# Eight-core fused gain and residual block: the third weight matrix is loaded into room of its own, and four engine queues are reordered

## The chip, the cores and the metric

The kernel runs on all 8 cores of one Trainium2 chip. Each core takes 16 of the 128 samples and no core waits for another. The metric is the device time of the slowest core, in microseconds. A core has TensorE (PE, matmuls), VectorE (DVE), ScalarE (ACT), GpSimd (POOL), SyncE (SP, which here only issues loads and stores) and 16 DMA engines. Each engine works through its own queue in order; semaphores tie the queues together.

## The reference

x has 128 samples of 1024 channels on 14 x 14 pixels, all float32.

```python
# layer 0
f = groupnorm(x)                                   # 32 groups
d2 = max(|f_s|^2 + |f_t|^2 - 2 f_s.f_t, 0)         # 196 x 196, per sample
D = sqrt(d2) * gauss_dist;  D = D / D.sum(axis=1)
M = D @ M0  (M0 = 1/196; repeated until it stands still)
x = x + M * f
# layer 1
h = bn((conv1x1(groupnorm(x), w1) + 1)**2)         # 1024 -> 256
h = bn((conv3x3(h, w2) + 1)**2)                    # 256 -> 256
h = bn((conv1x1(h, w3) + 1)**2)                    # 256 -> 1024
x = x + h + groupnorm(x)
```

## The kernel before

**Tiling.** A core's 16 samples form 8 pairs and 4 quads. `x_ring` holds four pairs (`SLOTS`), a slot for each pair; sample n is in slot n // 2 % 4. Every float32 operand of TensorE is split into a high part (rounded to the matmul type) and a low part (the rest), and a product is three matmuls: high x high, low x high, high x low. `f_room` holds the parts of a normalized sample; conv2's inputs use the same room, once conv1 has read it. The 3x3 convolution combines rows into four "points" (`points_of_rows`), so it takes 144 matmuls in a half of its outputs, for a quad.

**Stages.** For a sample: statistics on VectorE (`stat_pieces`, `moments_of`), a sum over the channels of a group on TensorE (`sum_group(0, pair)`), variance and root (`group_var`, `root_var`, `scale_of`), centring on ScalarE or VectorE (`center`), the high part on ScalarE (`f_hi_of`, L424) and the low part on VectorE (`f_lo_of`, L803). Then `gram` and `corner` on TensorE (L1116, L1123), `diag_of`, `copy_hl`, `add_rows`, `half_distances`, `root_d`, `damp`, `sum_rows`, `new_m`, `spread_m`, `gain_of`, and `x1_of` on VectorE (L759), which applies the gain; `square_of_x1` on ScalarE (L448) squares for the second normalization, whose sum is `sum_group(1, pair)`. Its f parts feed `conv1(q, i, m)` (quad, pair in it, half of the outputs; L1190 and L1195), `square1` (L467, L473) takes the result, VectorE and ScalarE make the points (L868 to L878, `points_hi_of` L479), then `conv2` (L1214), `square2`, `h2_hi_of`, `h2_lo_of`, `conv3` (L1233), `square3` (L515) and `add_last` (L910). GpSimd's `u_of` (L353) scales x for the residual.

**Order.** The queue of each engine is written out by hand. A prologue carries samples 0 to 3 to the start of conv1. Then `step(q)` runs for four quads: the rest of the convolutions of quad q, with the gain stage of the next quad (samples n = 4q + 4 to n + 3) put between its parts; the last step has none of that (`e` is false).

**Weights.** Raw w1 is loaded into `z` and `h1`. Raw w2 comes in two halves into the slots of pairs 2 and 3, raw w3 into the slot of pair 3 once the copies of w2's second half are over. For each piece ScalarE writes a high part (`w2_hi_of` L526, `w3_hi_of` L533) and its negative (`w2_neg_of` L529, `w3_neg_of` L537), and GpSimd starts an accumulating DMA that adds the whole weight to the negative, which leaves the low part (`w2_lo_of` L372, `w3_lo_of` L380). The first points of conv2 are written into `z`, where sums of w2 lie until then, and read rows of `h1` whose edges `zero_edges` clears. SyncE's queue around it is:

```python
sp.wait_ge(w2_hi, 2 * PT)
sp.wait_ge(w2_neg, 2 * PT)
sp.wait_ge(w2_lo[1][1], 16)
sp.dma_start(w3_raw, weights[:, W1 + W2:]).then_inc(w3_loaded, 16)
sp.wait_ge(w3_hi, 1)
sp.wait_ge(w3_neg, 1)
load(6)
load(7)
```

## Time and profile before

| | |
|---|---|
| time, median of 3 runs | 378.75 us (378.29 to 378.89) |
| the profiled execution | 378.55 us |
| its span, slowest core (core 7) | 376.7 us; the cores take 373.3 to 376.7 us |
| busy: PE, PEld, DVE, ACT, POOL | 320.8, 315.0, 296.0, 252.3, 152.7 us |
| mean granted TensorE clock, core 7 | 0.950 of full speed |
| chain that ended last | PE 74%, ACT 10%, DVE 9%, DMA 4% |

The span runs from the first to the last instruction of the slowest core. Times in the views are microseconds from its start. A timeline row gives start, length, engine, line, operation, output and inputs, and in brackets how long the engine had been idle and what released it; lengths of neighbouring rows overlap a little, as an instruction starts before the record of the last one ends. The granted clock is TensorE's, as a share of 2.4 GHz; 0.5 is its lower level, 1.2 GHz.

### The profile page before, as it was taken

What the parts mean: (1) busy time and instruction counts of PE and PEld (TensorE: products, weight loads), DVE (VectorE), ACT (ScalarE), POOL (GpSimd) and SP (SyncE); (2) the same over time, 40 slices, a digit from 0 to 9 for tenths busy, and PEclk for the clock granted to TensorE, in tenths of its full rate; (3) what the DMA queues carried; (4) which work ended last, traced back from release to release, by engine and by line L of the source; (5) the groups of instructions that cost most, each with busy time, mean ns of one, the idle gap of its engine ahead of it and who ended that gap; (6) DMA issues with size and microseconds to landing.
All of it is one profiled execution on the core that took longest, in us unless ns stands there. A gap on an engine that the chain in (4) does not pass through costs nothing.

```text
span 376.7 us, 5504 instructions; the slowest of 8 cores (373.3 to 376.7 us)
## 1 busy us (share of the span) xinstructions
PE 320.8 (85%) x1904; PEld 315.0 (84%) x1904; DVE 296.0 (79%) x691; ACT 252.3 (67%) x399; POOL 152.7 (41%) x169
## 2 busy tenths in 40 slices
PE   0174854976999899999998999989998999899895
PEld 0164744976999799999998999989997999899895
DVE  2799788919778899899979999989789998453264
ACT  1479779678369977559398865775699776524453
POOL 0003202049940279993000599770002997910000
PEclk9995765996999999999999999999999999999999
DMA  7967887137000003670000023940000233000035
GB/s 178 321 235 112 161 201 145 49 106 241 1 2 0 2 29 145 224 280 8 2 1 0 3 85 100 328 173 0 2 0 0 86 126 134 1 2 0 0 140 203
DMA packets 10251, 36.03 MB, mean 96 GB/s; under 512 B 1008, under 2 KB 2416, under 8 KB 9584
## 3 DMA queue, kind: packets, MB, share of 16 engines
q1 hardware_dynamic: 8784, 30.44, 23.2%
q0 software_dynamic: 1440, 5.24, 7.8%
q8 instruction: 15, 0.25, 0.3%
q14 instruction: 12, 0.10, 0.1%
HBM read 21.26 MB, written 12.85 MB: 91 GB/s over the span
## 4 chain that ended last, share of the span: by engine, by line
PE 74%; ACT 10%; DVE 9%; DMA 4%; issue 2%; SPq 1%; ACTq 0%; DVEq 0%
PE conv_ps L1214 28%; PE conv_ps L1233 16%; PE conv_ps L1190 8%; PE gram_ps L1116 6%; PE corner_ps L1123 4%; PE conv_ps L1195 4%; ACT f_room L424 3%; PE gram_ps L1130 3%; DVE f_room L803 2%; DMA x_ring<-x 2%; PE gram_ps L1132 2%; DMA x_ring<-weights 2%; ACT h L467 1%; ACT h L473 1%; DVE pieces L739 1%
## 5 line engine op out<-in xcount | busy, mean ns | idle before, releaser
L353 POOL TENSOR_SCALAR x_ring<-x_ring,u_scale,u_shift 128x196 f32<-128x196 f32 x128 | 128.1, 1016 | 12.2 <-DVE f_room L803 11.9
L1214 PE MATMUL conv_ps<-f_room,w 128*128 128x364 f32 (+1 forms) x576 | 108.1, 343 | 8.7 <-DVE f_room L878 8.7
L1214 PEld LDWEIGHTS conv_ps<-f_room,w 128*128 128x128 f32 x576 | 100.6, 193 | 9.2 <-issue 9.2
L1233 PE MATMUL conv_ps<-h_parts,w 128*128 128x392 f32 x384 | 75.5, 345 | 1.4 <-DVE h_parts L903 1.4
L1233 PEld LDWEIGHTS conv_ps<-h_parts,w 128*128 128x128 f32 x384 | 67.3, 188 | 1.8 <-DVE h_parts L903 1.8
L803 DVE SCALAR_TENSOR_TENSOR f_room<-x_ring,scale,f_room 128x1568 fp32r<-128x1568 f32 (+1 forms) x36 | 59.3, 1667 | 4.5 <-ACT f_room L424 4.5
L424 ACT ACTIVATE f_room<-x_ring,scale 128x1568 fp32r<-128x1568 f32 (+1 forms) x36 | 51.5, 1454 | 7.0 <-DVE scale L789 6.4
L1190 PE MATMUL conv_ps<-f_room,w 128*128 128x392 f32 x256 | 50.4, 350 | 0.0
L1190 PEld LDWEIGHTS conv_ps<-f_room,w 128*128 128x128 f32 x256 | 47.3, 193 | 0.0
L910 DVE SCALAR_TENSOR_TENSOR x_ring<-z,bn_scale,x_ring 128x392 f32<-128x392 f32 x64 | 37.8, 630 | 6.4 <-ACT z L515 6.3
L340 POOL TENSOR_TENSOR u_scale<-scale,ones 128x2 f32<-128x2 f32 x8 | 3.8, 478 | 94.9 <-DVE scale L789 94.5
L1116 PE MATMUL gram_ps<-f_room 128*128 128x392 f32 x128 | 28.8, 371 | 14.9 <-DVE f_room L803 14.3
L515 ACT ACTIVATE z<-conv_ps 128x392 f32<-128x392 f32 x64 | 30.7, 494 | 15.1 <-PE conv_ps L1233 14.6
L1116 PEld LDWEIGHTS gram_ps<-f_room 128*128 128x128 f32 x128 | 24.3, 205 | 16.8 <-issue 16.1
L739 DVE BATCH_NORM_STATS2 pieces<-x_ring 128x6 f32<-128x392 f32 x64 | 32.0, 554 | 7.7 <-DMA x_ring<-x 7.7
L759 DVE CUSTOM_DVE_ANT_1 x_ring<-x_ring,gain 128x1568 f32<-128x1568 f32 x16 | 28.3, 1782 | 0.6 <-ACT gain L456 0.5
L1195 PE MATMUL conv_ps<-f_room,w 128*128 128x392 f32 x128 | 25.5, 341 | 0.0
L448 ACT ACTIVATE f_room<-x_ring 128x1568 fp32r<-128x1568 f32 x16 | 24.2, 1513 | 0.5
L413 ACT ACTIVATE x_ring<-x_ring,neg_mean 128x1568 f32<-128x1568 f32 x15 | 23.9, 1593 | 0.0
L1174 PEld LDWEIGHTS stat_ps<-moments,const 128*128 128x128 f32 x32 | 5.9, 203 | 20.8 <-issue 12.9
L1195 PEld LDWEIGHTS conv_ps<-f_room,w 128*128 128x128 f32 x128 | 23.0, 188 | 0.0
L1174 PE MATMUL stat_ps<-moments,const 128*128 128x4 f32 x32 | 5.2, 232 | 20.3 <-DVE moments L751 15.4
(122 smaller groups left out, 467.1 us busy)
## 6 DMA issues: line engine op xcount, KB each, us to landing
x_ring<-x SPq DMA_DIRECT2D x14, 784.0 KB, 7.9
out<-x_ring SPq DMA_DIRECT2D x14, 784.0 KB, 4.0
x_ring<-weights SPq DMA_DIRECT2D x2, 1152.0 KB, 16.9
w<-weights POOLq DMA_DIRECT2D x2, 1024.0 KB, 11.0
x_ring<-x SPq DMA_DIRECT2D x4, 392.0 KB, 6.6
out<-x_ring SPq DMA_DIRECT2D x4, 392.0 KB, 2.6
w<-weights POOLq DMA_DIRECT2D x4, 384.0 KB, 6.3
x_ring<-weights SPq DMA_DIRECT2D x1, 1024.0 KB, 5.9
```

Source lines behind the costliest of these rows:

```text
L353: last = nc.gpsimd.tensor_scalar(at[:, j], at[:, j], u_scale[:, n % 2:n % 2 + 1], u_shift[:, n % 2, j:j + 1], ALU.mult, ALU.add)
L424: nc.scalar.activation(f_of(n, 0)[:, js], x_ring[:, n // 2 % SLOTS, n % 2, js], ACT.Identity, scale=scale[norm][:, n // 2 % SLOTS, n % 2:n ...
L515: nc.scalar.activation(z[:, j % ZB], conv_ps[bank][:, 0:2 * S], ACT.Square, bias=1.0).then_inc(emptied[bank], 1)
L739: last = nc.vector.bn_stats(pieces[:, s, a, :], row[:, a])
L759: nc.vector.tensor_tensor_reduce(out=at, in0=at, in1=gain[:, s].unsqueeze(1).to_broadcast([P, CJ, S]), scale=1.0, scalar=0.0, op0=ALU.mult ...
L803: nc.vector.scalar_tensor_tensor(f_of(n, 1)[:, js], x_ring[:, slot, s, js], scale[norm][:, slot, s:s + 1], f_of(n, 0)[:, js].bitcast(F32), ...
L910: nc.vector.scalar_tensor_tensor(at, z[:, j % ZB].rearrange("p (s n) -> p s n", s=2), bn_scale[:, BN_LAST + j:BN_LAST + j + 1], at, ALU.mu ...
L1116: nc.tensor.matmul(gram_ps[s][:, 0:2 * S], f[:, c, 0, 0:P], f[:, c].rearrange("p a n -> p (a n)"), start=c == 0, stop=False, skip_group_ch ...
L1190: nc.tensor.matmul(conv_ps[bank][:, 0:2 * S], w1[:, w, j * MID + m * P:j * MID + (m + 1) * P], fb[0][:, :, j], start=(j == 0 and w == 0), ...
L1195: last = nc.tensor.matmul(conv_ps[bank][:, 0:2 * S], w1[:, 0, j * MID + m * P:j * MID + (m + 1) * P], fb[1][:, :, j], start=False, stop=(j ...
L1214: last = nc.tensor.matmul(to, w2[:, w, i, k, dx * MID + m * P:dx * MID + (m + 1) * P], points_of(q, k, f)[:, i, :, GROUP * (left + dx - 1) ...
L1233: last = nc.tensor.matmul(conv_ps[bank][:, 0:2 * S], w3[:, w, (k * CJ + j) * P:(k * CJ + j + 1) * P], h2_parts[:, f, k, 2 * (pair % 2):2 * ...
```

## The change

Raw w3 gets room of its own: its first 512 columns in the part of `h1` that raw w1 doesn't use, the other 1536 in a new tile `w3_room`. SyncE loads both right behind raw w2, and samples 6 and 7 no longer wait for w3's copies. ScalarE makes the high part and the negative in two parts, each with its own semaphore. The orders of all four compute queues are new, in the prologue and in the step.

```diff
+        w3_room = sb("w3_room", [P, W3 - 2 * MID])
...
-        w3_raw = slots[1][:, 0:W3]
+        W3_CUT = 2 * MID
+        w3_raw = [(h1_all[:, 4 * MID:4 * MID + W3_CUT], slice(0, W3_CUT)), (w3_room[:, :], slice(W3_CUT, W3))]
...
                 sp.dma_start(slots[k][:, 0:W2 // MC], weights[:, at:at + W2 // MC]).then_inc(w2_loaded[k], 16)
+            for (raw, at), loaded in zip(w3_raw, w3_loaded):
+                sp.dma_start(raw, weights[:, W1 + W2 + at.start:W1 + W2 + at.stop]).then_inc(loaded, 16)
             sp.wait_ge(w2_hi, PT)
...
             sp.wait_ge(w2_lo[1][1], 16)
-            sp.dma_start(w3_raw, weights[:, W1 + W2:]).then_inc(w3_loaded, 16)
-            sp.wait_ge(w3_hi, 1)
-            sp.wait_ge(w3_neg, 1)
             load(6)
             load(7)
```

GpSimd's prologue:

```diff
             w2_lo_of(2, 0)
             w2_lo_of(3, 0)
+            w2_lo_of(0, 0)
             w1_lo_of()
-            w2_lo_of(0, 0)
             w2_lo_of(1, 0)
             w2_lo_of(2, 1)
             w2_lo_of(3, 1)
             w2_lo_of(0, 1)
+            w2_lo_of(1, 1)
             zero_edges()
-            w2_lo_of(1, 1)
-            w3_lo_of()
             u_terms_of(0)
             u_of(0)
+            w3_lo_of()
             u_of(1)
```

ScalarE: `square1` of the first quad also waits for `w3_hi[0]` and `w3_neg[0]`; `w3_hi_of(part)` and `w3_neg_of(part)` copy one part. The end of its prologue (the earlier part is reordered too):

```diff
+            f_hi_of(1, 0, 0)
             root_d(3)
-            gain_of(2)
-            f_hi_of(1, 0, 0)
             f_hi_of(1, 1, 0)
             f_hi_of(1, 0, 1)
-            w2_neg_of(0, 1)
-            w2_neg_of(1, 1)
+            gain_of(2)
+            f_hi_of(1, 1, 1)
+            w3_hi_of(0)
             gain_of(3)
-            f_hi_of(1, 1, 1)
+            w2_neg_of(2, 1)
             square_of_x1(2)
             square_of_x1(3)
+            w2_neg_of(3, 1)
+            bn_root()
             w2_hi_of(2, 1)
             root_var(1, 1)
+            w2_neg_of(0, 1)
             w2_hi_of(3, 1)
             w2_hi_of(0, 1)
             f_hi_of(1, 2)
             f_hi_of(1, 3)
             square1(0, 0, 0)
+            w2_neg_of(1, 1)
+            w3_neg_of(1)
+            w3_hi_of(1)
+            square1(0, 0, 1)
             w2_hi_of(1, 1)
-            w3_neg_of()
-            square1(0, 0, 1)
-            w3_hi_of()
```

`w3_neg_of(0)` stands ahead of `gain_of(1)`. VectorE's prologue now reads, from `f_lo_of(0, 1, 0)` on: the four `stat_pieces` of samples 2 and 3, `diag_of(0)`, `moments_of(1)`, `f_lo_of(0, 1, 1)`, `group_var(0, 1)`, `center(0, 2)`, `half_distances(0)`, `w2_outer_of(0)`, `scale_of(0, 1)`, `damp(0)`, `w2_outer_of(1)`, `diag_of(1)`, `new_m(0)`, `f_lo_of(0, 2)`, `w2_sums_of(0)`, `half_distances(1)`, `x1_of(0)`, `damp(1)`, `diag_of(2)`, `new_m(1)`, `f_lo_of(0, 3)`, `x1_of(1)`; further down:

```diff
             scale_of(1, 0)
+            center(1, 1)
             half_distances(3)
             new_m(2)
-            center(1, 1)
+            f_lo_of(1, 0, 0)
             damp(3)
+            f_lo_of(1, 1, 0)
+            new_m(3)
             x1_of(2)
-            new_m(3)
-            f_lo_of(1, 0, 0)
-            f_lo_of(1, 1, 0)
             x1_of(3)
             f_lo_of(1, 0, 1)
             f_lo_of(1, 1, 1)
             group_var(1, 1)
             center(1, 2)
             scale_of(1, 1)
+            batchnorm()
             center(1, 3)
-            batchnorm()
```

VectorE's step:

```diff
                     moments_of(b + 1)
+                    group_var(0, b + 1)
                 points_of_rows(q, 0, 0)
                 points_of_rows(q, 0, 1)
                 points_lo_of(q, 0, 0)
                 if e:
-                    group_var(0, b + 1)
+                    scale_of(0, b + 1)
                 points_lo_of(q, 0, 1)
                 points_of_rows(q, 1, 0)
                 if e:
-                    scale_of(0, b + 1)
+                    f_lo_of(0, n)
                 points_lo_of(q, 1, 0)
+                if e:
+                    stat_pieces(n + 2, range(0, 2))
+                    f_lo_of(0, n + 1)
                 points_of_rows(q, 1, 1)
...
                 rows_of(q, 0, 1)
                 if e:
+                    half_distances(n + 1)
+                    new_m(n)
                     stat_pieces(n + 3, range(2, 4))
+                    damp(n + 1)
                     moments_of(b + 2)
```

TensorE's prologue takes `sum_group(0, 1)` and `add_rows(0)` ahead of `gram(1)`, and `spread_m(0)` ahead of `add_rows(1)`. Its step:

```diff
                 conv1(q, 1, 0)
+                if e:
+                    sum_group(0, b + 1)
                 conv1(q, 1, 1)
-                if e:
-                    sum_group(0, b + 1)
                 conv2(q, 0, 0, [0])
                 conv2(q, 0, 1, [0])
                 conv2(q, 0, 2, [0])
                 conv2(q, 0, 3, [0])
+                if e:
+                    gram(n)
                 conv2(q, 0, 0, [1])
-                if e:
-                    gram(n)
-                conv2(q, 0, 1, [1])
                 if e:
                     corner(n)
                     gram(n + 1)
+                conv2(q, 0, 1, [1])
+                if e:
+                    add_rows(n)
                 conv2(q, 0, 2, [1])
...
                 if e:
                     gram(n + 2)
+                    corner(n + 2)
+                    gram(n + 3)
                 conv3(a, 0, [1])
                 if e:
-                    corner(n + 2)
+                    add_rows(n + 2)
                 conv3(a, 1, [1])
-                if e:
-                    gram(n + 3)
-                    add_rows(n + 2)
                 conv3(a, 2, [1])
+                if e:
+                    corner(n + 3)
                 conv3(a, 3, [1])
-                if e:
-                    corner(n + 3)
```

## Rows read from the trace of the kernel before

**Rows 1.** which stretches the time lies in: busy time of each engine by stretch.
```profile
core 7: us, PE busy (x) PEld busy (x) DVE busy (x) ACT busy (x) POOL busy (x), PEclk, DMA share, GB/s
0.00:63.48 63.48, 27.16 (x140) 24.98 (x141) 48.20 (x131) 43.08 (x71) 9.48 (x16) 0.78 0.81 200
63.48:87.96 24.48, 18.96 (x100) 18.90 (x100) 15.84 (x39) 15.96 (x18) 7.63 (x12) 0.92 0.36 92
87.96:170.03 82.07, 79.29 (x476) 78.40 (x477) 72.13 (x168) 57.67 (x94) 56.85 (x64) 0.96 0.27 98
170.03:249.43 79.40, 76.63 (x477) 75.75 (x477) 71.67 (x168) 57.67 (x94) 38.24 (x39) 1.00 0.21 73
```

**Rows 2.** the chain of waits in order of time: start, length, what.
```profile
71.15 0.74 ACT w L526
71.91 5.89 DMA x_ring<-weights
77.82 1.92 ACT w L537
...
81.29 1.79 ACT w L533
83.08 0.75 ACT h L467
...
87.96 10.59 PE conv_ps L1214 x45
...
170.03 7.94 PE conv_ps L1214 x45
```

**Rows 3.** timeline of TensorE ahead of the first conv2: start, length, instruction, [idle before].
```profile
63.04 0.59 PE L1174 MATMUL stat_ps<-moments,const 128*128 128x4 f32 x2 [4.89 <-ACT f_room L448]
...
77.84 3.05 PE L1190 MATMUL conv_ps<-f_room,w 128*128 128x392 f32 x16
...
87.96 8.37 PE L1214 MATMUL conv_ps<-f_room,w 128*128 128x392 f32 x32 [5.52 <-DVE f_room L878]
```

**Rows 4.** timeline of TensorE in an undisturbed step.
```profile
164.41 3.04 PE L1190 MATMUL conv_ps<-f_room,w 128*128 128x392 f32 x16
...
170.03 7.94 PE L1214 MATMUL conv_ps<-f_room,w 128*128 128x392 f32 x45 [1.03 <-DVE f_room L878]
...
203.47 2.30 PE L1233 MATMUL conv_ps<-h_parts,w 128*128 128x392 f32 x12
207.41 1.67 PE L1116 MATMUL gram_ps<-f_room 128*128 128x392 f32 x8 [1.63 <-DVE f_room L803]
```

**Rows 5.** timeline of ScalarE ahead of the first conv2.
```profile
61.38 1.51 ACT L448 ACTIVATE f_room<-x_ring 128x1568 fp32r<-128x1568 f32 x1
```

**Rows 6.** timeline of VectorE ahead of the first conv2.
```profile
58.96 1.79 DVE L759 CUSTOM_DVE_ANT_1 x_ring<-x_ring,gain 128x1568 f32<-128x1568 f32 x1
```

**Rows 7.** DMA issues of the first 40 us: size of one, us to landing.
```profile
w<-weights POOLq DMA_DIRECT2D x1, 1024.0 KB, 12.2
...
x_ring<-x SPq DMA_DIRECT2D x2, 784.0 KB, 12.2
```

**Rows 8.** timeline of GpSimd: the accumulating load of w3.
```profile
80.14 0.87 POOL L380 DMA_DIRECT2D w<-weights  x1 [19.80 <-ACT w L537]
```

**Rows 9.** timeline of ScalarE in the same step as rows 4.
```profile
203.76 1.62 ACT L424 ACTIVATE f_room<-x_ring,scale 128x1568 fp32r<-128x1568 f32 x1 [0.18 <-PE conv_ps L1214]
```

**Rows 10.** timeline of VectorE in the same step as rows 4.
```profile
165.35 0.45 DVE L751 TENSOR_SCALAR moments<-moments 128x1 f32<-128x1 f32 x2
166.31 0.73 DVE L868 TENSOR_TENSOR z<-h 128x392 f32<-128x392 f32 x1 [0.51 <-ACT h L473]
...
175.68 1.85 DVE L803 SCALAR_TENSOR_TENSOR f_room<-x_ring,scale,f_room 128x1568 fp32r<-128x1568 f32 x1
```

**Rows 11.** timeline of SyncE: the load of samples 6 and 7.
```profile
83.11 0.85 SPq L270 DMA_DIRECT2D x_ring<-x  x2
```

**Rows 12.** busy time of each engine around the load of samples 6 and 7.
```profile
92.00:96.00 4.00, 4.00 (x21) 4.00 (x20) 4.00 (x6) 4.00 (x4) 4.00 (x3) 0.78 0.04 16
```

More of the change, by code:

```diff
@@ L181, in build @@
         stored = [[sem(f"stored{h}_{i}") for i in range(SLOTS)] for h in range(2)]
-        w1_loaded, w3_loaded = sem("w1_loaded"), sem("w3_loaded")
+        w1_loaded = sem("w1_loaded")
+        w3_loaded, w3_hi, w3_neg = ([sem(f"w3_{what}{part}") for part in range(2)] for what in ("loaded", "hi", "neg"))
         w2_loaded = [sem(f"w2_loaded{k}") for k in range(MC)]
@@ L378, in w3_lo_of @@
             def w3_lo_of():
-                pool.wait_ge(w3_neg, 1)
+                for done in w3_neg:
+                    pool.wait_ge(done, 1)
                 nc.gpsimd.dma_start(w3[:, 1], weights[:, W1 + W2:], accum_op=ALU.add).then_inc(w3_lo, 16)
@@ L549, in step @@
                 square1(q, 1, 0)
+                if e:
+                    root_var(0, b + 1)
                 points_hi_of(q, 0, 0)
+                if e:
+                    center(0, n)
                 points_hi_of(q, 0, 1)
@@ L650, in _ @@
             w1_neg_of()
+            w1_hi_of()
             copy_hl(0)
-            w1_hi_of()
+            w2_hi_of(2, 0)
+            center(0, 3)
+            root_var(0, 1)
             root_d(0)
-            w2_hi_of(2, 0)
+            w2_neg_of(2, 0)
+            f_hi_of(0, 2)
             copy_hl(1)
-            w2_neg_of(2, 0)
+            f_hi_of(0, 3)
+            gain_of(0)
             w2_neg_of(3, 0)
-            root_var(0, 1)
-            center(0, 3)
-            gain_of(0)
             w2_hi_of(3, 0)
-            f_hi_of(0, 2)
+            w2_hi_of(0, 0)
             root_d(1)
-            square_of_x1(0)
-            f_hi_of(0, 3)
             w2_neg_of(0, 0)
-            w2_hi_of(0, 0)
-            gain_of(1)
-            w2_neg_of(1, 0)
-            bn_root()
             w2_hi_of(1, 0)
             copy_hl(2)
-            w2_neg_of(2, 1)
+            w3_neg_of(0)
+            gain_of(1)
+            square_of_x1(0)
+            w2_neg_of(1, 0)
             square_of_x1(1)
             root_d(2)
-            w2_neg_of(3, 1)
             copy_hl(3)
@@ L996, in step @@
                 if e:
-                    half_distances(n + 3)
                     new_m(n + 2)
@@ L1001, in step @@
                 if e:
+                    half_distances(n + 3)
+                    f_lo_of(1, n + 1)
                     damp(n + 3)
                 add_last(a, 6)
+                add_last(a, 7)
                 if e:
@@ L1044, in _ @@
             moments_of(0)
+            batchnorm_eps()
+            eyes()
             group_var(0, 0)
-            eyes()
-            batchnorm_eps()
+            center(0, 1)
             scale_of(0, 0)
-            center(0, 1)
             f_lo_of(0, 0, 0)
@@ L1052, in _ @@
             f_lo_of(0, 1, 0)
-            f_lo_of(0, 1, 1)
             stat_pieces(2, range(0, 2))
-            diag_of(0)
             stat_pieces(2, range(2, 4))
             stat_pieces(3, range(0, 2))
+            stat_pieces(3, range(2, 4))
+            diag_of(0)
+            moments_of(1)
+            f_lo_of(0, 1, 1)
+            group_var(0, 1)
+            center(0, 2)
             half_distances(0)
-            stat_pieces(3, range(2, 4))
+            w2_outer_of(0)
+            scale_of(0, 1)
+            damp(0)
+            w2_outer_of(1)
             diag_of(1)
-            damp(0)
-            moments_of(1)
-            w2_outer_of(0)
-            group_var(0, 1)
             new_m(0)
-            scale_of(0, 1)
+            f_lo_of(0, 2)
+            w2_sums_of(0)
             half_distances(1)
-            center(0, 2)
             x1_of(0)
-            f_lo_of(0, 2)
             damp(1)
-            w2_sums_of(0)
+            diag_of(2)
             new_m(1)
             f_lo_of(0, 3)
-            diag_of(2)
             x1_of(1)
-            w2_outer_of(1)
             half_distances(2)
@@ L1224, in conv3 @@
                 if pair == 0 and j == 0 and 0 in inputs:
-                    pe.wait_ge(w3_hi, 1)
+                    for done in w3_hi:
+                        pe.wait_ge(done, 1)
                     pe.wait_ge(w3_lo, 16)
@@ L1247, in step @@
                 conv1(q, 1, 0)
[L1248 removed]
                 if e:
                     sum_group(0, b + 1)
+                conv1(q, 1, 1)
                 conv2(q, 0, 0, [0])
@@ L1330, in _ @@
             corner(0)
+            sum_group(0, 1)
+            add_rows(0)
             gram(1)
-            add_rows(0)
             corner(1)
-            sum_group(0, 1)
             sum_rows(0)
+            spread_m(0)
             add_rows(1)
-            spread_m(0)
             gram(2)
+            corner(2)
             sum_rows(1)
-            corner(2)
             spread_m(1)
+            add_rows(2)
             gram(3)
-            add_rows(2)
             corner(3)
```

111 lines of the change are left out of this document (51 added, 60 removed).

## The prediction

> **What bounds the kernel now.** I first cut the span at the starts of the four 3x3 convolutions (one for each group of four samples, conv2 in the code), since TensorE does the same work between two of them [rows 1]. The view gives 63.48 us to the first conv1, 24.48 us from there to the first conv2, then 82.07 us for the first step and 79.40 us for the second; the third and the last follow the second. TensorE is busy for 76.6 of 79.4 us of a step, so a step is TensorE's work and 2.8 us of gaps. The 87.96 us before are another matter: TensorE is busy in half of them, and chains of small operations over four samples set the pace. What can be gained lies there.
>
> Second, the chain of waits ahead of the first conv2 [rows 2]. It runs through the load of the raw w3, 5.89 us, issued at 71.91 us because its place is the slot of samples 6 and 7, which raw w2 fills until the last copy of w2. ScalarE sits behind it in its queue: its negated copy (1.92 us) stands before `square1(0,0,1)`, its plain copy (1.79 us to the next) before `square1(0,1,0)`, and only that square, at 83.08 us, lets conv2 begin 4.88 us later. TensorE had the sums for that square ready at 78.0 us, just after the fourth conv1 had started at 77.84 us [rows 3]. The reader is to see that ScalarE is 5.1 us late, that TensorE then sits idle for 5.52 us [rows 3], and what follows: the granted clock is 0.96 in that step and 1.00 in the next [rows 1], and the same 45 matmuls of conv2 take 10.59 us in it against 7.94 us later [rows 2], 2.65 us more. This is the whole difference of 82.07 and 79.40 us.
>
> **The change part by part.** The profiled execution took 378.55 us, of which 376.70 us are span and 1.85 us lie around it; the median of the three times is 0.2 us above it. The sum is made against 378.55.
>
> *The w3 load.* It joins the loads at the start, behind w2, and no copy waits for it after 41 us, where the first new one stands. The same megabyte takes 5.89 us alone [rows 2], and raw w2, ahead of it in the queue, is in use from 27 us on, so it is there some 10 us early. The cut needs two more activations. A copy of 768 columns takes 0.74 us in the chain and the one of 2048 columns 1.79 [rows 2], so 0.11 us of each is fixed, and four pieces cost 0.2 us more than two.
>
> *From the first conv1 to the first conv2.* Three conv1 take 14.36 us (63.48 to 77.84 us). ScalarE has, from the end of `square_of_x1(3)` to `square1(0,1,0)`: seven copies of w2 of 768 columns (0.74 us each [rows 2]), two f_hi of 1.5 us, two squares with their affine of 1.7 us, both copies of the large part of w3 (2 x 1.37 us), two small roots (0.2 us), and about 0.4 us of waiting for `center(1,3)`, which now stands behind `batchnorm`. That makes 14.9 us, and TensorE needs 0.5 us to start conv1 plus 14.36 us. It is a tie within 0.2 us. From the start of the fourth conv1 to conv2 it is then 5.04 us (0.16 us to the square, 4.88 us from there [rows 2]) to 5.62 us (an undisturbed step: 164.41 to 170.03 us [rows 4]); I take 5.25. So 24.48 becomes 19.6 us: **-4.9 us**, with ends at -5.2 and, if ScalarE is up to 2 us late, -3.0.
>
> *The clock.* TensorE would sit idle for under 1 us ahead of conv2, as in the undisturbed step, where 1.03 us of idling left conv2 at 7.94 us [rows 4]. That is **-2.65 us**. It is all or most of it; the other end is 0, if the gap stays long.
>
> *Up to the first conv1.* The gate is `sum_group(1,1)` at 63.04 us, which waits for `square_of_x1(3)` (61.38 to 62.89 us) [rows 3, 5]; that waits for `x1_of(3)`, at 58.96 us [rows 6]. I walked the new queues of the four engines against each other with the durations of the old trace. The sum of the second pair is taken some 3 us sooner, as the statistics of samples 2 and 3 stand before `diag_of(0)` and `f_lo_of(0,1,1)`; half of it is lost again as gram(1) then starts after an idle stretch and `x1_of(0)` stands behind w2's sums. `new_m(3)` no longer stands behind `x1_of(2)`, so `gain_of(3)` is ready at 57.3 us, `x1_of(3)` starts at 57.4 and the square ends at 61.2 us. That is **-1.6 us**. Some sixty waits were placed by hand, so the ends are -3.5 and +1.0 us. The w1 low part is added later, behind three loads of w2, at about 39.6 us; it takes 12.2 us [rows 7] and is needed at 61.8 us. GpSimd's `w3_lo_of` waits behind `u_of(0)` and goes out near 79 us, as now (80.14 us [rows 8]), needed when conv3 starts, over 30 us later.
>
> *The step's orders.* They remove no gap: TensorE's two of an undisturbed step are 1.03 us ahead of conv2 and 1.63 us ahead of gram(n+2) [rows 4]. The second hangs on a chain that stays: conv2's end frees the room of the points, f_hi (203.76 us [rows 9]), f_lo, gram. The changed order adds one wait: `sum_group(0,b+1)` now stands ahead of `conv1(q,1,1)`. The moments that it needs end at 165.80 us, while the fourth conv1 starts at 164.41 us now [rows 4, 10]. TensorE waits 1.4 us with the fourth conv1 queued behind; VectorE then runs four small operations of `group_var` before `points_of_rows`, which start near 167.0 us instead of 166.31 us [rows 10]. Part of this lies in the old gap, so conv2 moves by 0.65 us. It applies in two steps (the first has its moments ready, the last has no statistics): **+1.3 us**, ends 0 and +2.6. Inside a step I find two new waits, 0.45 us at `sum_group(0,b+2)`, behind `stat_pieces` and `damp(n+1)`, and 0.4 us at `corner(n+3)`, which wants `half_distances(n+2)` and has two pieces of conv3 less ahead of it. Both are about as small as the error of the walk, so I take 0.5 us for a step of the three: **+1.5 us**, ends 0 and +2.6.
>
> The sum is -1.6 - 4.9 - 2.65 + 1.3 + 1.5 = -6.35 us, which gives **372.2 us**.
>
> *A rule to weigh.* Samples 6 and 7 would now be loaded at about 77 us, when the last low part of w2 has landed, and not at 83.11 us [rows 11]; by 92 us the load and that of w3 were over [rows 12]. The Trainium skill, DMA: Bandwidth & Descriptors, section SWDGE vs HWDGE vs iDMA, says that the queues written by GpSimd and by SyncE are served in turn inside each DMA engine. By it the added load of w3, starting 2 us after, would take half the engines from samples 6 and 7; this rival is priced below from rows.
>
> **The rivals.** (a) *ScalarE stays late.* It is at a tie in my walk; 2 us of delay (by a copy, or `center(1,3)`) make TensorE's gap 3 us and more, and part of the clock's 2.65 us is lost as well, 1.9 us say. For it speaks that the same copies must still be done; against it that no load is waited for. 372.2 + 2 + 1.9 gives 376.1 us.
>
> (b) *The steps hold.* None of the new waits shows, and the prologue gains up to its end of -3.5: 378.55 - 4.9 - 2.65 less 1.6 to 3.0 us gives 369.4 to 368.0; I take 369.0 us. For it speaks that the walk puts each wait under 0.7 us.
>
> (c) *The steps lose more than the start gains*, the slower side. The place is `gram(n)`, which TensorE now reaches 1.5 us sooner in conv2, with f_lo(n) needed as early. In the old step f_lo(n) runs from 175.68 to 177.53 us [rows 10], and the part of conv2 ahead of `gram(n)` ends at 177.97 us [rows 4], 0.4 us later. If VectorE has it no sooner, each step stalls by 1.1 us, and with 1.3 us at the boundary and 0.85 us inside that is 3.25 us a step. It decides from 3.05 us a step, a third of the 9.15 us that the start gains. 378.55 - 9.15 + 9.75 gives 379.2 us. Against it: in the new order f_lo(n) stands ahead of two pieces of work that it stood behind.
>
> (d) *Samples 6 and 7 late.* Issued near 77.5 us, they land by 89.7 us if they take the 12.2 us that a load of their size took in the first burst [rows 7]; `stat_pieces(6)` would want them near 88.7 us. VectorE waits 1 us with f_lo(n+1) behind: 373.2 us.
>
> (e) *The load of w3 is not the cause*: something else that ends last (a low part of w2, the zeroed edges, now behind `w2_lo_of(1,1)`) holds the first points as long. I place these near 73 us against 78 us for the square, so this is unlikely; with only the 1.6 us and 2.8 us lost in steps it gives 379.75, and without those losses 377.0 us, which I take.
>
> **How the numbers follow.** The forecast, 370.5 to 374.5 us, has 0.55; (a) 0.12; (b) 0.16; (c) 0.05; (d) 0.07; (e) 0.05. The likeliest is 372.2 us. The range of 8 in 10 leaves out the outer part of (b) and all above (a)'s value: 368.8 to 376.4 us. A measurement of this kernel can tell 0.2%, 0.8 us, from no change. Slower by more is (c) and a little of (e): 0.06. Within 0.2%: the rest of (e) that lies above 378.0: 0.02. Faster: 0.92.
>
> **What would show it.** Right: no load stands in the chain of waits after 60 us; `square1(0,1,0)` starts within 0.5 us of the third conv1's end; the gap ahead of the first conv2 is under 1.5 us and its 45 matmuls take about 8 us; first conv1 near 61.8 us, first conv2 near 81.4 us. The three full steps take about 80.5, 80.5 and 79.9 us. For (a) ScalarE's queue ends last there; for (b) steps of 79.4 us; for (c) steps over 82 us with waits for f_lo; for (d) VectorE waiting for x once, in the first step. The forecast is wrong if the walk of the first 60 us missed a wait, since that part is the least certain, or if the other cores, whose spans differ by 3.4 us, don't follow the slowest.

## The result and the profile after

The changed kernel took **381.89 us** (median of 4, 381.81 to 382.65) against 378.65 us (median of 4) for the kernel before, run beside it: a ratio of 1.0085, 95% interval 1.0061 to 1.0109. The forecast was 372.2 us, with a range of 368.8 to 376.4 us: wrong in sign and outside the range. One thing has to be said ahead of the rows: in some executions, of either kernel, the granted clock of a pair of cores (0 and 1, 2 and 3, 4 and 5 or 6 and 7) drops to 0.81, for about 160 us in the four traces that show it; I call this a *long fall*, and an execution without one undisturbed, and the result above has one in each of its executions of the changed kernel and in none of the kernel before.

The view of the cores, changed kernel, profiled execution (381.81 us):

```profile
core 0: 365.0 us, clock 0.972
core 1: 365.9 us, clock 0.965
core 2: 380.0 us, clock 0.888
core 3: 379.8 us, clock 0.887
core 4: 366.0 us, clock 0.971
core 5: 364.7 us, clock 0.965
core 6: 379.7 us, clock 0.888
core 7: 379.5 us, clock 0.887
```

Four cores needed 365 to 366 us, which is 10 us less than the 373.3 to 376.7 us of the kernel before; four needed 380 us, and the slowest core sets the time. The slices of the page (40 equal ones, granted clock of core 2 in tenths) show it at once:

```profile
PEclk9997956999999888888888888888889999999999
```

The table of busy time by stretch measures it. Core 2:

```profile
core 2: us, PE busy (x) PEld busy (x) DVE busy (x) ACT busy (x) POOL busy (x), PEclk, DMA share, GB/s
80.00:120.00 40.00, 38.37 (x245) 37.75 (x245) 34.81 (x86) 31.50 (x46) 19.10 (x25) 1.00 0.18 44
120.00:160.00 40.00, 40.00 (x221) 39.87 (x220) 33.55 (x79) 24.48 (x47) 27.30 (x36) 0.82 0.46 162
160.00:200.00 40.00, 40.00 (x229) 39.79 (x229) 30.75 (x81) 27.46 (x41) 0.00 (x0) 0.81 0.00 1
280.00:320.00 40.00, 38.37 (x238) 37.84 (x238) 36.32 (x83) 30.09 (x54) 25.14 (x22) 1.00 0.21 82
```

And core 0 of the same execution:

```profile
core 0: us, PE busy (x) PEld busy (x) DVE busy (x) ACT busy (x) POOL busy (x), PEclk, DMA share, GB/s
120.00:160.00 40.00, 39.24 (x238) 38.44 (x237) 37.09 (x87) 27.08 (x51) 34.10 (x36) 1.00 0.46 162
160.00:200.00 40.00, 38.37 (x246) 37.74 (x245) 35.00 (x86) 31.46 (x47) 2.43 (x3) 1.00 0.00 1
```

Same program, same stretch, the same 162 GB/s: at 0.81 TensorE is busy all 40 us and starts 229 matmuls instead of 246. The level lies between the two of the clock, 1.2 and 2.4 GHz (0.81 of 2.4 is 1.94 GHz). On core 2 it begins near 121.6 us, in mid-step, after TensorE has worked without a gap since 116.96 us, and ends near 281 us. Core 0 came back from the same gap at 116.94 us and kept its clock, so the order and the timing of the instructions alone don't decide it. By the spans it costs 380.0 - 365.4 (the mean of the other four cores) = 14.6 us, more than the 10 us that the change gave those four.

The rule of the Trainium skill that bears on it (TensorE: Matmul & The Clock Gate, section Seeing it yourself) is a limiter of peak current that takes a whole die to 13/16 of the clock soon after a third core of it starts dense matmuls, holds it while the load lasts, and is not tripped by zeros. The level agrees (0.81); the reach and the length don't: here pairs fall, and the load goes on when the clock returns. By the rule all four cores of a die would lose the clock alike, which the spans of cores 0 and 2 contradict. Elsewhere the reach does fit: on the chip called C below, each of the four executions with a long fall has all four cores of one die slowed, to 383 to 398 us.

**Where the clock holds**, the rows of before have their answers in a later execution of the changed kernel (run e13 below, 366.1 us of span). By stretch, cut at the starts of conv1 and conv2, as rows 1, core 2:

```profile
0.00:60.23 60.23, 26.79 (x141) 24.97 (x141) 47.65 (x131) 41.86 (x69) 5.71 (x11) 0.83 0.79 206
60.23:80.95 20.72, 19.17 (x99) 18.87 (x100) 18.17 (x43) 17.59 (x22) 13.35 (x22) 0.92 0.58 114
80.95:160.15 79.20, 76.81 (x477) 75.36 (x477) 71.76 (x168) 57.75 (x94) 53.80 (x61) 1.00 0.33 104
```

63.48, 24.48 and 82.07 us [rows 1] have become 60.23, 20.72 and 79.20 us, and the granted clock of the first step is 1.00 instead of 0.96. TensorE's timeline, answering to rows 3 and 4:

```profile
59.78 0.59 PE L1185 MATMUL stat_ps<-moments,const 128*128 128x4 f32 x2 [4.45 <-ACT f_room L451]
...
74.84 3.13 PE L1201 MATMUL conv_ps<-f_room,w 128*128 128x392 f32 x16
77.81 1.59 PE L1206 MATMUL conv_ps<-f_room,w 128*128 128x392 f32 x8
80.95 4.35 PE L1225 MATMUL conv_ps<-f_room,w 128*128 128x392 f32 x24 [1.55 <-DVE f_room L887]
...
118.11 1.67 PE L1127 MATMUL gram_ps<-f_room 128*128 128x392 f32 x8 [1.63 <-DVE f_room L812]
...
155.18 0.38 PE L1185 MATMUL stat_ps<-moments,const 128*128 128x4 f32 x2 [0.62 <-DVE moments L760]
155.43 3.15 PE L1201 MATMUL conv_ps<-f_room,w 128*128 128x392 f32 x16
158.41 1.59 PE L1206 MATMUL conv_ps<-f_room,w 128*128 128x392 f32 x8
160.15 2.14 PE L1225 MATMUL conv_ps<-f_room,w 128*128 128x392 f32 x11
```

The gap ahead of the first conv2 is 1.55 us where it was 5.52 us [rows 3]. The one at `gram(n+2)` stays at 1.63 us. The wait for the moments is there, 0.62 us long, and the gap ahead of conv2 of the second step has gone. TensorE waits for nothing else in the first step. ScalarE's timeline, answering to rows 2 and 5:

```profile
58.12 1.51 ACT L451 ACTIVATE f_room<-x_ring 128x1568 fp32r<-128x1568 f32 x1
...
69.26 1.47 ACT L544 ACTIVATE w<-w_room 128x1536 fp32r<-128x1536 f32 x1
70.63 1.47 ACT L539 ACTIVATE w<-w_room 128x1536 fp32r<-128x1536 f32 x1
...
74.90 0.88 ACT L472 ACTIVATE h<-conv_ps 128x392 f32<-128x392 f32 x1 [0.53 <-PE conv_ps L1206]
```

No load stands between these, and the last line is `square1(0,1,0)`: ScalarE had been waiting 0.53 us for TensorE instead of coming 5.1 us after it. VectorE's timeline (the first line answers to rows 6, the last to rows 10):

```profile
55.82 1.79 DVE L768 CUSTOM_DVE_ANT_1 x_ring<-x_ring,gain 128x1568 f32<-128x1568 f32 x1
...
76.59 1.36 DVE L877 TENSOR_TENSOR z<-h 128x392 f32<-128x392 f32 x1 [0.26 <-ACT h L478]
77.88 0.86 DVE L878 TENSOR_TENSOR z<-h 128x392 f32<-128x392 f32 x1
...
83.47 0.57 DVE L877 TENSOR_TENSOR z<-h 128x392 f32<-128x392 f32 x1 [0.55 <-ACT h L478]
83.95 0.56 DVE L878 TENSOR_TENSOR z<-h 128x392 f32<-128x392 f32 x1
...
154.67 0.45 DVE L760 TENSOR_SCALAR moments<-moments 128x1 f32<-128x1 f32 x2
```

GpSimd's (the second line answers to rows 8):

```profile
71.77 3.95 POOL L355 TENSOR_SCALAR x_ring<-x_ring,u_scale,u_shift 128x196 f32<-128x196 f32 x8
75.65 0.77 POOL L383 DMA_DIRECT2D w<-weights  x1
76.30 7.00 POOL L355 TENSOR_SCALAR x_ring<-x_ring,u_scale,u_shift 128x196 f32<-128x196 f32 x8
```

And the stretch of the loads of w3 and of samples 6 and 7, by 4 us, answering to rows 11 and 12:

```profile
80.00:84.00 4.00, 3.05 (x18) 3.08 (x19) 3.05 (x8) 3.97 (x5) 3.83 (x5) 1.00 0.99 269
84.00:88.00 4.00, 4.00 (x25) 4.00 (x24) 3.56 (x5) 3.97 (x4) 3.82 (x5) 1.00 0.95 217
88.00:92.00 4.00, 4.00 (x27) 3.97 (x26) 3.79 (x6) 0.88 (x2) 4.00 (x4) 1.00 0.00 0
```

Both loads were over by 88 us, and nothing waited for them.

### The profile page after: what moved, and what is told of

Read it like the earlier page. It is cut to its first block, busy times and chain, and to the rows that moved or that the text cites. A ratio compares the mean times of both kernels' runs of the same rounds, so it can differ in the third digit from the quotient of the medians.

```text
span 380.0 us, 5508 instructions; the slowest of 8 cores (364.7 to 380.0 us)
## 1 busy us (share of the span) xinstructions
PE 335.6 (88%) x1904; PEld 329.5 (87%) x1904; DVE 294.0 (77%) x691; ACT 254.3 (67%) x401; POOL 133.6 (35%) x169
## 4 chain that ended last, share of the span: by engine, by line
PE 77%; DVE 11%; ACT 6%; DMA 2%; issue 2%; SPq 1%; ACTq 0%; DVEq 0%
PE conv_ps L1225 28%; PE conv_ps L1245 17%; PE conv_ps L1201 12%; PE conv_ps L1206 6%; PE gram_ps L1127 5%; DVE f_room L812 4%; PE corner_ps L1134 3%; DMA x_ring<-x 2%; PE gram_ps L1141 2%; ACT f_room L427 2%; PE gram_ps L1143 1%; DVE pieces L748 1%; ACT f_room L451 1%; ACT x_ring L416 1%; PE stat_ps L1185 1%
## 5 line engine op out<-in xcount | busy, mean ns | idle before, releaser
L355 POOL TENSOR_SCALAR x_ring<-x_ring,u_scale,u_shift 128x196 f32<-128x196 f32 x128 | 110.9, 885 | 20.1 <-DVE f_room L812 19.8
L1225 PE MATMUL conv_ps<-f_room,w 128*128 128x364 f32 (+1 forms) x576 | 111.0, 350 | 1.9 <-DVE f_room L887 1.9
L1225 PEld LDWEIGHTS conv_ps<-f_room,w 128*128 128x128 f32 x576 | 103.5, 202 | 2.8 <-issue 2.5
L1245 PE MATMUL conv_ps<-h_parts,w 128*128 128x392 f32 x384 | 79.2, 360 | 1.4 <-DVE h_parts L912 1.4
L1245 PEld LDWEIGHTS conv_ps<-h_parts,w 128*128 128x128 f32 x384 | 71.5, 202 | 1.8 <-DVE h_parts L912 1.8
L1201 PE MATMUL conv_ps<-f_room,w 128*128 128x392 f32 x256 | 54.6, 371 | 0.0
L1201 PEld LDWEIGHTS conv_ps<-f_room,w 128*128 128x128 f32 x256 | 50.8, 212 | 0.0
L342 POOL TENSOR_TENSOR u_scale<-scale,ones 128x2 f32<-128x2 f32 x8 | 8.7, 1084 | 118.6 <-DVE scale L798 118.4
L1127 PE MATMUL gram_ps<-f_room 128*128 128x392 f32 x128 | 30.8, 392 | 9.8 <-DVE f_room L812 9.7
L1127 PEld LDWEIGHTS gram_ps<-f_room 128*128 128x128 f32 x128 | 26.3, 223 | 11.1 <-issue 10.7
L1206 PE MATMUL conv_ps<-f_room,w 128*128 128x392 f32 x128 | 27.0, 357 | 0.0
L484 ACT ACTIVATE f_room<-z 128x784 fp32r<-128x784 f32 x16 | 13.7, 854 | 17.0 <-DVE z L881 10.9
L1206 PEld LDWEIGHTS conv_ps<-f_room,w 128*128 128x128 f32 x128 | 24.7, 205 | 0.0
```

The costliest lines, as they stand in the source:

```text
L355: last = nc.gpsimd.tensor_scalar(at[:, j], at[:, j], u_scale[:, n % 2:n % 2 + 1], u_shift[:, n % 2, j:j + 1], ALU.mult, ALU.add)
L1127: nc.tensor.matmul(gram_ps[s][:, 0:2 * S], f[:, c, 0, 0:P], f[:, c].rearrange("p a n -> p (a n)"), start=c == 0, stop=False, skip_group_ch ...
L1201: nc.tensor.matmul(conv_ps[bank][:, 0:2 * S], w1[:, w, j * MID + m * P:j * MID + (m + 1) * P], fb[0][:, :, j], start=(j == 0 and w == 0), ...
L1206: last = nc.tensor.matmul(conv_ps[bank][:, 0:2 * S], w1[:, 0, j * MID + m * P:j * MID + (m + 1) * P], fb[1][:, :, j], start=False, stop=(j ...
L1225: last = nc.tensor.matmul(to, w2[:, w, i, k, dx * MID + m * P:dx * MID + (m + 1) * P], points_of(q, k, f)[:, i, :, GROUP * (left + dx - 1) ...
L1245: last = nc.tensor.matmul(conv_ps[bank][:, 0:2 * S], w3[:, w, (k * CJ + j) * P:(k * CJ + j + 1) * P], h2_parts[:, f, k, 2 * (pair % 2):2 * ...
```

## The experiments

Two questions: what brings the long falls, and what do the parts of the change give where none happens. For the first there were four explanations: the new orders of the steps (TensorE working with less idle time); the new start (a short gap ahead of the first conv2, or the time at which the dense work sets in); the 1.63 us gap at `gram(n+2)`, 5 us after which the fall began; or no property of this kernel, but the chip and the moment. Four chips were used; only kernels run on one chip together are compared, and each had the kernel before beside it. Long falls are counted from the span and the mean clock of each core. Most cost 12 to 16 us. Three on chip D cost only 8 to 10 us, and in some executions a core's mean clock went down to 0.79 to 0.84 and its span up to 392 to 406 us; no trace here shows either kind.

**Chip A** (kernel before: 378.99 us median, a long fall in 2 of 13 executions).

The changed kernel with the four step functions of before:

```diff
                 conv1(q, 1, 0)
+                conv1(q, 1, 1)
                 if e:
                     sum_group(0, b + 1)
-                conv1(q, 1, 1)
...
```

> The start and the w3 load of the changed kernel, the four step functions of the kernel before. Theory A (the fall of the granted clock to 0.81 comes from the start: TensorE goes from conv1 into conv2 and through the first step without its idle and low-clock stretch): some cores fall from about 121 us on as in the changed kernel, spans of 365 and 380 us, time 381 to 383 us. Theory B (it comes from the new order of the steps): no core falls, every clock above 0.95, all spans near 365 us, time 367 to 368 us.

Measured: 383.30 us, a long fall in 4 of 4. Cores 2, 3, 6 and 7 of the profiled execution had none and took 365.3 to 367.7 us; the other four fell at 122.0 to 122.5 us and took 380.4 to 381.1 us. So the orders of the steps aren't needed for it.

The kernel before with the changed step functions (the reverse of that edit, in all four of them):

> The start and the w3 load of the kernel before, the step functions of the changed kernel. Theory A: no core falls, and as the steps' orders turn out to cost or give nearly nothing (79.2 us a step against 79.4), the time is 377.5 to 379 us. Theory B: some cores fall to 0.81 for some 160 us, which costs 15 us, 392 to 394 us. The forecast had put 2.8 us on these orders, which would be 381.4 us without any fall.

Measured: 378.88 us, ratio 0.9984 [0.9971, 0.9997]; a long fall in 5 of 12. The new orders alone are worth 0.6 us, a gain where I had forecast a loss of 2.8 us. The fall of the profiled execution came in another step, on core 2 near 210.8 us, 5.2 us after that step's gap at `gram(n+2)`. Core 2:

```profile
200.00:212.00 12.00, 10.37 (x66) 10.00 (x65) 11.47 (x24) 10.80 (x15) 3.54 (x5) 0.98 0.00 1
212.00:216.00 4.00, 4.00 (x26) 3.91 (x26) 3.50 (x15) 2.80 (x10) 4.00 (x6) 0.81 0.01 2
```

The kernel before with the w3 loads of the change alone (so samples 6 and 7 no longer wait for w3's copies either; the copies stay at their old places, in two parts):

```diff
+            for (raw, at), loaded in zip(w3_raw, w3_loaded):
+                sp.dma_start(raw, weights[:, W1 + W2 + at.start:W1 + W2 + at.stop]).then_inc(loaded, 16)
...
-            sp.dma_start(w3_raw, weights[:, W1 + W2:]).then_inc(w3_loaded, 16)
...
-            w3_neg_of()
+            w3_neg_of(0)
+            w3_neg_of(1)
+            w3_hi_of(0)
             square1(0, 0, 1)
-            w3_hi_of()
+            w3_hi_of(1)
```

> The kernel before, with only the early load of w3 into room of its own and its copies in two parts at their old places. conv2 should start some 5 us sooner and the first step run at the full clock: 378.6 - 5.0 - 2.6 = 371 us without a fall. Theory A: some cores fall, spans near 384 us, time 385 to 387 us. Theory B, or a variant of A in which conv1 must also start sooner: no fall, 371 us.

Measured: 379.68 us, a long fall in 2 of 4; undisturbed 372.5 to 372.8 us, ratio 0.9831 [0.9810, 0.9852]. TensorE's timeline of its slowest core (7):

```profile
84.79 7.93 PE L1223 MATMUL conv_ps<-f_room,w 128*128 128x392 f32 x45 [0.76 <-DVE f_room L887]
```

The early load alone takes the gap from 5.52 to 0.76 us and the first 45 matmuls of conv2 from 10.59 us [rows 2] to 7.93 us. This is the forecast's central mechanism, shown by itself; it gives some 6.4 us.

The changed kernel with the gap put back, by five operations of VectorE ahead of the first points:

```diff
+            def pad(q, count):
+                dve.wait_ge(affine[0], 4 * q + 3)
...
+                for i in range(count):
+                    after(dve, padded, q * count + i)
+                    nc.vector.tensor_scalar(w3_room[:, :], w3_room[:, :], 1.0, None, ALU.mult).then_inc(padded, 1)
...
+                if q == 0:
+                    pad(q, 5)
                 points_of_rows(q, 0, 0)
```

> The changed kernel with five extra VectorE operations (0.95 us each, on room that nothing else uses) ahead of the first points, which put back an idle stretch of TensorE of about 5.9 us before the first conv2. Theory A: TensorE's clock drops for a few us, as in the kernel before, and no core falls later: 366.9 + 4.9 + 2.6 = 374 to 375 us. Theory B (the steps' orders), or a cause that lies in conv1's earlier start: the fall stays, 387 to 390 us.

Measured: 382.18 us, a long fall in 2 of 4; undisturbed 375.4 us, ratio 0.9905 [0.9884, 0.9926]. TensorE, core 4:

```profile
86.12 6.16 PE L1237 MATMUL conv_ps<-f_room,w 128*128 128x392 f32 x21 [6.25 <-DVE f_room L888]
```

A gap of 6.25 us, longer than the one of before, doesn't keep the falls away, and it costs 1.8% of the kernel's time by the ratios (0.9905 against the 0.9723 of the changed kernel, below), some 7 us.

**Chip B** (kernel before: 393.67 us, a long fall in 9 of 9, so no ratio against it says anything of the change).

The changed kernel with ten more matmuls ahead of `gram(n+2)`, to fill the gap:

```diff
                 if e:
+                    fill(10)
                     gram(n + 2)
```

> The changed kernel with ten extra matmuls ahead of gram(n+2) in each step that has one, on data already there and into columns of PSUM that nothing reads; they fill TensorE's gap of 1.63 us there. In both profiles with the new start the granted clock fell 4.7 to 5.2 us after TensorE came back from that gap in the first step. Theory G (coming back to work from this gap sets the fall off): no fall at 121 us, all clocks above 0.95, 367 us. Theory P (it is the sum of TensorE's full-clock work since the start, and the place is chance): falls stay, as often and as early, 382 us.

Measured: 368.87 us, a long fall in 2 of 6.

The changed kernel with the batch norm's scale and shift multiplied by zero:

```diff
-                nc.vector.tensor_tensor(bn_scale[:, :], bn_in[:, 0, :], bn_std[:, :], ALU.mult).then_inc(bn_chain, 1)
+                nc.vector.tensor_scalar(bn_scale[:, :], bn_std[:, :], 0.0, None, ALU.mult).then_inc(bn_chain, 1)
```

> The changed kernel with the scale and shift of all three batch norms multiplied by zero, so that conv2 and conv3 work on zeros; instructions, waits and sizes stay. Theory D (the fall answers to the current that TensorE draws, which depends on the data): no core falls, spans of 365 us everywhere, 367 us. Theory T (it answers to how TensorE's instructions follow each other, whatever the data): falls as before, 382 us.

Measured: 383.14 us, a long fall in 5 of 5 executions and in 17 of their 20 pairs of cores. The table by stretch for core 0:

```profile
120.00:124.00 4.00, 4.00 (x29) 3.96 (x29) 4.00 (x10) 3.85 (x8) 1.76 (x5) 1.00 0.00 0
144.00:148.00 4.00, 4.00 (x24) 4.00 (x23) 3.18 (x5) 3.55 (x3) 1.28 (x3) 1.00 0.79 316
148.00:152.00 4.00, 4.00 (x23) 4.00 (x22) 4.00 (x7) 2.80 (x4) 3.88 (x5) 0.88 0.74 224
152.00:156.00 4.00, 3.89 (x20) 3.54 (x19) 3.03 (x12) 1.61 (x3) 4.00 (x10) 0.81 0.47 177
```

The instructions and their order are those of the changed kernel, but the clock no longer falls near 122 us: in this execution it falls on all eight cores at 148 to 150 us, 7 to 9 us after the second step's conv1, on real data, has begun behind conv2 and conv3 on zeros.

The changed kernel with VectorE held back by four operations in the first step, so that TensorE pauses behind 85 us:

```diff
                 points_of_rows(q, 1, 0)
+                if q == 0:
+                    pad(4)
                 if e:
                     f_lo_of(0, n)
```

> The changed kernel with four extra VectorE operations (3.8 us) ahead of f_lo(n) in the first step, so that TensorE pauses some 3 us near 87 us and everything behind moves by 3 us. Theory P: the pause breaks the stretch of full-clock work and falls become rarer than 5 in 5 executions; fast ones take 370 us. Theory G: the fall comes some 5 us after one of the two gaps, and is as frequent: 385 us.

Measured: 373.78 us, a long fall in 1 of 6. On core 2 TensorE then waits 3.55 us, up to 89.01 us, and the granted clock is 0.50 from 88 to 92 us; the pause costs 5 us in all.

The changed kernel, unchanged:

> The changed kernel itself beside the others, to count in how many executions cores fall on this chip. If the fall belongs to the kernel: some pair of cores in nearly every execution, 381.5 to 382.7 us. If the first five executions were chance: several executions without any fall, 367 us.

Measured: 368.60 us (368.36 to 382.44), a long fall in 1 of 5, on the chip where the kernel before had one each time. What the first result suggested, that the change brings the falls, is turned round here.

**Chip C** (kernel before: 382.88 us, one long fall in 11).

The changed kernel with zeros wherever TensorE reads: as above, and with the scales of the first normalization zero and the roots of one taken:

```diff
-                nc.vector.scalar_tensor_tensor(scale[n][:, j % SLOTS], mean_sq[n][:, :], 1.5, rec[n][:, :], ALU.add,
+                nc.vector.scalar_tensor_tensor(scale[n][:, j % SLOTS], mean_sq[n][:, :], 0.0, rec[n][:, :], ALU.mult,
```

> As the zero-data run, but the normalizations are multiplied by zero too (the distances are set to one, so that all stays finite): gram, corner, conv1, conv2 and conv3 all work on zeros, with the same instructions and waits. In the zero-data run 17 of 20 pairs of cores fell, in its profile at 148 to 150 us, 7 to 9 us after conv1 had come back to real data. Theory S (the fall answers to a rise in what TensorE draws): there is no rise left, no pair falls, 367 to 369 us. Theory T (it answers to the timing of the instructions alone, or to chance): pairs fall as in the changed kernel or the zero-data run, 382 us.

Measured: 368.27 us (367.93 to 369.35), no fall on any core in five executions.

> The changed kernel again, beside the kernel before, on whatever chip is given. So far it fell in 5 of 5 executions and then in 1 of 5, the kernel before in 0 of 4, 2 of 13 and 9 of 9. Theory K (the fall belongs to the kernel): the changed one falls in most executions again, 382 us. Theory C (each chip has its own proneness, and a kernel's pattern shifts it either way): any share, but where no pair falls 367 to 369 us against 378 to 379, ratio 0.973.

The changed kernel on this chip: 371.93 us (370.89 to 372.98), ratio 0.9715 [0.9683, 0.9746], no long fall in 8. But cores 0 to 3 took 367.7 to 370.1 us and cores 4 to 7 364.6 to 366.5 us: the first four drop to 0.81 for 8 to 16 us in the conv1 of every step. Core 0 of this run, by stretch:

```profile
144.00:148.00 4.00, 4.00 (x22) 4.00 (x21) 3.10 (x8) 2.21 (x3) 2.79 (x5) 0.81 0.93 314
```

Core 4 of this run:

```profile
144.00:148.00 4.00, 4.00 (x24) 4.00 (x23) 3.11 (x7) 2.48 (x2) 2.31 (x4) 1.00 0.93 296
```

Core 0 of the kernel on zeros, same chip:

```profile
144.00:148.00 4.00, 4.00 (x24) 4.00 (x23) 3.17 (x5) 3.70 (x3) 1.31 (x4) 1.00 0.99 394
```

With zeros the short drops are gone, and cores 0 to 3 take 364.4 to 366.4 us: the short drops hang on the data that TensorE works on. For the long falls this run proves nothing, as the changed kernel on real data had none on this chip either (0 of 8). What bears on those is the run before with zeros in part of the work: 5 of 5 executions with a fall, against 1 of 5 with real data on the same chip, and in its trace they begin some 26 us later than in the first result's. That suggests a dependence on the data and doesn't prove it.

The early w3 load alone, again:

> The kernel before with the early load of w3 alone, a second time. Without a fall 372 to 373 us (ratio 0.983), as in its two undisturbed executions. Theory K: it falls less often than the changed kernel, as conv1 starts 3 us later in it. Theory C: its share has nothing to do with that, it may be above the changed kernel's.

Measured: 376.81 us, ratio 0.9841 [0.9811, 0.9871], a long fall in 1 of 5.

The filled gap, again:

> The changed kernel with TensorE's gap ahead of gram(n+2) filled by ten matmuls, a second time, beside the changed kernel. Theory G (coming back from this gap sets the fall off): clearly fewer falls than the changed kernel in the same call. Theory C: about as many. Undisturbed 368 to 369 us in both, as the matmuls only fill a wait.

Measured: 373.01 us, a long fall in 2 of 8 beside 0 of 8 for the changed kernel. With 2 of 6 on chip B, the gap at `gram(n+2)` isn't needed for a long fall.

**Chip D** (kernel before: 379.45 us, a long fall in 3 of 11). All four are kernels of above.

> The changed kernel beside its relatives. If its early, unbroken full-clock work makes falls likelier (theory K): more executions with a fall than for the early load alone and for the pause, on whatever chip. If only the chip decides (theory C): about the same share in all four. Undisturbed 367 to 369 us.

The changed kernel: 368.85 us (367.92 to 382.91), ratio **0.9723** [0.9707, 0.9739], a long fall in 2 of 6.

> The new start and the old steps. Theory K: as many falls as the changed kernel, as the start is the same. Undisturbed cores at 365.3 to 367.7 us as before, so 368 to 369.5 us: the new steps are worth under 1 us.

New start with the old steps: a median of 380.24 us, since 4 of 6 had a long fall; undisturbed 369.25 and 369.43 us, ratio 0.9744 [0.9724, 0.9763].

> The early load of w3 alone, conv1 3 us later than in the changed kernel. Theory K: falls rarer than in the changed kernel. Theory C: the same share. Undisturbed 372.5 us.

The early load alone: a median of 383.25 us, a long fall in 4 of 6; undisturbed 373.4 and 373.5 us.

> The changed kernel with a pause of TensorE of some 3 us near 87 us in the first step. It fell in 1 of 6 executions on the second chip. Theory K: rarer than the changed kernel, and then its median, 373 to 374 us undisturbed, beats the changed kernel's on a prone chip. Theory C: the same share, 388 us where it falls.

The pause: a median of 387.37 us, a long fall in 4 of 7; undisturbed 373.7 to 375.0 us, ratio 0.9881 [0.9859, 0.9902]. On chip B it was 1 in 6: the pause doesn't keep the falls away.

Long falls counted over all of it: the kernel before 0 of 4 (first result), 2 of 13, 9 of 9, 1 of 11 and 3 of 11, together 15 of 48; the changed kernel 5 of 5, 1 of 5, 0 of 8 and 2 of 6, together 8 of 24. The totals are nearly equal shares, but equal totals don't say that the kernel plays no part: beside each other the two kernels had 5 of 5 against 0 of 4 in the first result, and 1 of 5 against 9 of 9 on chip B, each a difference that chance alone would give less than once in a hundred, and in opposite directions. On chip A the new start with the old steps had 4 of 4 against 2 of 13. **What stays open** is what brings a long fall: the chip matters (the same kernel had 9 of 9 on one and 1 of 11 on another), the data seem to, and which kernel is hit more often changes with the chip. The tests of the start, the steps, the gaps and a pause found no part of the kernel whose removal ends the falls.

## Why the prediction was wrong, and where it was right

**The step that failed** is the one on the clock: "That is -2.65 us. It is all or most of it; the other end is 0". It took the granted clock as something that only rises once a gap is shortened, since the only step with a clock below 1.00 was the one after the 5.52 us gap [rows 1]. The first runs showed a lower clock that comes in the middle of gapless work, some 5 us after the last wait of TensorE: 0.81 for 160 us on pairs of cores. In the profiled execution the slowest core with a full clock took 366.0 us and the slowest of all 380.0 us; without the 14 us between them the 381.8 us would be 367.8 us. What brings these falls stays open, as said above. Neither my range nor a rival had it: I treated one profiled execution and three times that agree within 0.2% as the whole of what this kernel can do.

A second miss lies under the first. Where the clock holds, the kernel is 10 to 11 us faster, by a ratio of 0.972, where the forecast was 6.35 us, a ratio of 0.983, and the fast end of the range was 0.974. Of the 4.2 us between the sum (-6.35 us) and the spans of e13 (-10.6 us), 3.7 us lie in the steps, which were to cost 2.8 us and gave 0.9 us; the start, with its clock term, gave 9.7 us for 9.15 us.

**The steps of the sum, against an undisturbed execution of the changed kernel (e13):**
- *The clock* (-2.65) holds there: first step 79.20 us against 82.07 us, and the same 45 matmuls in 7.93 us with the early load alone. That is the expected cause and, on the slowest core, the expected size.
- *First conv1 earlier* (-1.6): mis-sized. The mean start of `sum_group(1,1)` over the eight cores went from 61.63 to 58.35 us, -3.3 us, near my end of -3.5. My walk put `x1_of(3)` at 57.4 us; it ran at 55.82 us. So the walk held the four queues up by 1.6 us that the trace doesn't have.
- *First conv1 to first conv2* (-4.9): -3.8 us on the slowest core (24.48 to 20.72 us), -3.7 us in the mean of the eight. The tie of ScalarE came out as worked to half a microsecond (ScalarE was 0.53 us early). Mis-sized is the stretch from the fourth conv1 to conv2, 6.11 us on the slowest core and not 5.25 us. On it the first subtraction of the points took 1.36 us beside GpSimd's `u_of`. On the other seven cores it took 0.69 to 0.76 us, also beside `u_of`; there the stretch is 5.44 to 5.51 us and the gap 0.88 to 0.95 us. Core 7:

```profile
79.52 6.39 PE L1225 MATMUL conv_ps<-f_room,w 128*128 128x392 f32 x36 [0.88 <-DVE f_room L887]
```

- *The boundary wait* (+1.3): the right sign, but far smaller. The wait exists, 0.62 us instead of 1.4 us, because the moments were ready at 155.12 us, only 0.6 us after the third conv1's last matmul. It takes the place of the old 1.03 us gap ahead of conv2: from the first of the four conv1 to conv2 it is 18.78 us (141.37 to 160.15 us) against 18.65 us (151.38 to 170.03 us) before, so conv2 moves by 0.13 us and not by 0.65 us.
- *The waits inside a step* (+1.5): wrong in sign. The two inner waits of 0.45 and 0.4 us never appear, and the full steps took 79.20, 79.19 and 78.90 us against 79.40 us; with the orders alone the kernel gained 0.6 us. Which of the moved operations makes the rest of a step 0.3 us shorter, no run here shows.
- *The added activations* and *GpSimd's late part of w3*: hidden, as said; the load went out at 75.65 us (80.14 us before [rows 8]).

The spans of the slowest cores close the sum: -3.25, -3.76, -2.65 and -0.93 us (the last for the three steps) make -10.6 us, from 376.7 to 366.1 us. The time is 368 to 369 us, which was nearest to rival (b), at 369.0 us with a chance of 0.16. Its reason, that the new waits don't cost anything, holds; that the steps would gain a little it didn't say. (a) didn't happen (ScalarE was early), (c) neither (no wait for f_lo but the old 1.63 us), (d) neither (both loads over by 88 us), (e) is refuted by the early load alone, whose gap is 0.76 us. On the rule that was weighed there, of the Trainium skill (DMA: Bandwidth & Descriptors, section SWDGE vs HWDGE vs iDMA), that queues of GpSimd and SyncE are served in turn: DMA share was 0.99 and 0.95 between 80 and 88 us, and the two loads were finished before their deadline, so sharing may have happened and cost nothing.

**What the change is worth.** Where no long fall happens, 10 to 11 us: ratio 0.9723 and 0.9715 on chips D and C, of which the early load alone is 6 us (0.983 and 0.984). On chip D the undisturbed executions put the new start at 4 us more (373.4 to 369.3 us) and the steps at 0.6 us (to 368.7 us). No kernel tried is faster than the changed one where the clock holds.

## What to carry to other kernels

Read the granted clock of every core before you read anything else of a result: a difference of a per cent between two kernels on eight cores may be a drop of the clock on two of them that either kernel can have, and one chip and four executions can't tell. For a time forecast of a kernel whose TensorE is 88% busy, a term for it belongs in the range: here some 15 us in a third of all executions. And of a moved order, write down what leaves the old place as carefully as what arrives at the new one.

## What the runs showed of the hardware that I hadn't expected

- The granted clock can stay at 0.81 for 160 us on cores 2 and 3 while cores 0 and 1 of the same die stay at 1.00. In the changed kernel it went from 121.6 to 281 us, in the old start with new steps from 210.8 to 369 us, with zeroed conv2 and conv3 from 149 to 309 us. On chip C the falls took all four cores of a die.
- A wait of TensorE of 3.55 us in dense work was followed by a granted clock of 0.50 (the pause, core 2); after one of 0.76 us (the early load alone) and one of 1.55 us (the changed kernel) the clock stayed at 1.00.
- On chip C, cores 0 to 3 have short drops to 0.81 in each conv1, whatever kernel on real data runs there; they cost 3 to 4 us (367.7 to 370.1 us against 364.6 to 366.5 us).
- VectorE's tensor_tensor of two 128x392 operands took 0.56 to 0.57 us alone and, in the four in a row beside GpSimd's tensor_scalar, 0.55 to 0.87 us, once 1.36 us; GpSimd's eight operations took 3.95 us ahead of the points and 7.00 us beside them. The Trainium skill, SBUF — State Buffer, section Who interferes with whom, says that a VectorE instruction with two inputs in SBUF and a GpSimd instruction that reads SBUF lock each other out; the longer ones of these rows, on both engines, agree with it, while the third of the four, at 0.55 us, took no longer than alone.
